# Source-order run sums by products with pick matrices, tile by tile, in a two-layer graph network

## The chip, the cores and the metric

The kernel runs on one core of a Trainium2 chip. The core has TensorE (PE in the profile: products, and transposes as products with the identity), VectorE (DVE), ScalarE (ACT), GpSimd (POOL) and SyncE (SP), the last of which here only issues DMAs. POOL issues the gathers and scatters by index. The metric is the device time of one execution, in microseconds.

## The reference

x has 100000 rows of 128 values, in fp32; 25000 edges go from `src` to `dst` and come sorted by `dst`. Two networks follow each other, each added to x and normalized:

```
alpha = segment_softmax(leaky_relu((xw @ a_i)[row] + (xw @ a_j)[col], 0.2), col, N)
edge_feat = B_inv[:, None] * segment_sum(alpha[:, None] * xw[row], col, N)     # xw = x @ W
out = D_inv[:, None] * segment_sum(alpha[:, None] * edge_feat[col], row, N)    # = hconv(x, W) + b
out1 = prelu(hconv(x, W1, ...), a);  L0 = prelu(hconv(out1, W2, ...) + x, a);  x = layernorm(x + L0)
m = gelu(concat(x[src], edge_attr) @ W1 + b1) @ W2 + b2
L1 = layernorm(x + segment_sum(m, dst)) * gamma + beta;                        x = layernorm(x + L1)
```

`row` is `src` and `col` is `dst`. So each convolution sums over edges of one `dst` (in the order given), then over edges of one `src`, which needs the edges in source order. D is the number of edges of a source, B of a target. Most rows of x have no edge; they are computed by themselves ("bare rows").

## The kernel before, in words

25000 edges are padded to 25088 = 128 x 196. Partition p holds 196 edges that follow one another in the order at hand; `t` counts them, and a chunk is seven `t` (G = 7, C = 28 chunks). A run is a stretch of edges with one key (one source, in the source order); it lies along one partition and may go on in the next. The program is a row of stages with a barrier of all engines between two (`phase`); at each barrier POOL's queue is drained and each semaphore of the stage is cleared by one instruction.

The order of the stages: `indices` (sorting), `gather_dst`, `conv_edges` and `conv_nodes` for layer 0, `first_rows`, `conv_rows` with most of the bare rows (`BareRows`), `conv_edges` and `conv_nodes` for layer 1, `second_rows`, and then the edge network's stages.

`conv_nodes` ends with attention coefficients `coef` for the gathered 128 x 196 edge rows `big` and then calls `running_sums(nc, B, "s", coef, ...)`. In this stage DVE, ACT and POOL multiply rows by their coefficients (`scale_rows` L951, L960), then DVE sums along each run from its end to its start by 130 scans a half (L986), one for each column; column 129 counts the edges. One product on PE (L994) takes over what runs in later partitions hold (`extra`). `running_sums` is also used in target order, which stays.

`first_rows` then takes chunk by chunk, in two overlapped steps. DVE's `fix_step` (L1258) adds `extra` where a run goes on; PE transposes (L1337), ACT copies (L1353), PE multiplies by the second weights `w1s` (L1342); DVE divides by column 129 and adds b1 (reciprocal L1321, L1324), ACT takes the negative part (L1358), DVE applies the PReLU (L1305) and takes two dot products of each row, the scores for the next layer (L1310, L1313); SP stores the chunk into `hidden`. ACT and DVE work from the PSUM banks that PE fills.

`second_rows` has the same front (L1258, L1728, L1733, L1653, L1656) and adds x, which POOL gathers by source (L1816), twice (L1662, L1664): to the convolution, and for the residual. DVE then applies PReLU and sums each row (L1690), ACT takes squares (L132) and roots (L1772, L1773), and DVE normalizes to y (L1671), which SP stores into `mixed`; PE transposes y (L1722) and multiplies by `m1s` (L1739), which ACT copies to `ms` (L1744) and SP stores into `mixed_m`. A second normalization gives the row for sources without an incoming edge (factor L1759, L1702, L1706, squares, roots, L1681, L1683), which POOL scatters to the output (L1835). Four chunks are in work at a time; `turns` writes their interleaving, so that in a turn every engine does its part of chunks c, c-1, c-2 and c-3 in a fixed order. POOL's order is: the seven gathers of chunk c, then the seven scatters of chunk c-3. Buffers alternate by two; `ms` is a single one.

The stages before leave scores by source run; `propagate` (L909 to L913) spreads a value from a run's start over the run.

## Time and profile before

| | us |
|---|---|
| median of 3 runs | 3953.63 (3952.7 to 3956.88) |
| profiled execution | 3952.34 |
| its span, first to last instruction | 3950.6 |

```profile
PE 1248.7 (32%) x3654; PEld 767.0 (19%) x3654; DVE 3095.6 (78%) x13867; ACT 1856.1 (47%) x7210; POOL 2350.3 (59%) x2372
DVE  7875655269979988999887997887886787788775
POOL 7747747767740007777712773477776674277776
PEclk9996555557755557777755775566665555555555
```

The first line is the busy time of each engine, its share of the span and its instructions. The others cut the span in 40 slices of 98.8 us; a digit is the busy share in tenths, and for PEclk the clock that was granted to TensorE, in tenths of its full speed. As the stages are serial, the slices show them in turn: the twelfth to fifteenth hold the first removed stage and `first_rows`, the 25th to 31st the second removed stage and `second_rows`.

### The profile page before, as it was taken

The numbers are of one execution on the slowest core, as the hardware profiler recorded it, in microseconds if no ns is written. First come the engines' busy times: TensorE is split into PE (matmuls) and PEld (weight loads), VectorE is DVE, ScalarE is ACT, GpSimd is POOL, SyncE is SP. The second block draws the span as 40 slices with busy tenths as digits, with TensorE's granted clock in tenths as the row PEclk, the third lists the DMA queues.
The fourth block names the chain that finished last, engine by engine and source line by source line (L and its number), as shares of the span: only waits on it lengthen the run. The fifth ranks groups of instructions, "written<-read, shape, count | busy, mean of one in ns | idle before, by whom it ended". The sixth has DMA issues, their size and how long they took to land. (4 is left out here: it accounts for less than half of the span.)

```text
span 3950.6 us, 40078 instructions
## 1 busy us (share of the span) xinstructions
PE 1248.7 (32%) x3654; PEld 767.0 (19%) x3654; DVE 3095.6 (78%) x13867; ACT 1856.1 (47%) x7210; POOL 2350.3 (59%) x2372
## 2 busy tenths in 40 slices
PE   0011210005503545555401550244443342132221
PEld 0000100002203432222200220243433110122221
DVE  7875655269979988999887997887886787788775
ACT  0001324008841217888730884376665686155553
POOL 7747747767740007777712773477776674277776
PEclk9996555557755557777755775566665555555555
DMA  2213420044510114444304541122222443334332
GB/s 58 61 40 116 135 90 1 1 165 146 149 43 24 57 59 115 131 131 131 109 7 170 151 148 34 49 95 96 93 97 81 135 155 101 36 69 76 72 75 48
DMA packets 131906, 350.73 MB, mean 89 GB/s; under 512 B 49469, under 2 KB 53262, under 8 KB 130008
## 3 DMA queue, kind: packets, MB, share of 16 engines
q0 software_dynamic: 75264, 127.10, 15.8%
q1 hardware_dynamic: 54936, 215.01, 14.7%
q10 hardware_dynamic: 1600, 7.69, 0.5%
q14 instruction: 99, 0.81, 0.1%
q8 instruction: 7, 0.11, 0.0%
HBM read 183.47 MB, written 169.17 MB: 89 GB/s over the span
## 5 line engine op out<-in xcount | busy, mean ns | idle before, releaser
L1190 POOL DMA_INDIRECT big<-sums,s_dstart_i x392 | 374.9, 956 | 267.2 <-POOLq L1113 136.8
L1030 POOL DMA_INDIRECT big<-hidden,src_start_i x196 | 187.7, 958 | 381.3 <-POOLq L1266 321.9
L986 DVE TENSOR_TENSOR_SCAN big<-psum,big 128x99 f32<-128x99 f32 x1300 | 331.5, 339 | 34.9 <-ACT big L960 34.7
L2142 POOL DMA_INDIRECT v_y<-mixed,dst_start_i x196 | 187.8, 958 | 157.5 <-POOLq L938 92.0
L1816 POOL DMA_INDIRECT g_x<-in_x,s_gather x196 | 191.7, 978 | 133.0 <-POOLq L938 71.0
L1835 POOL DMA_INDIRECT out_rows<-g_result,s_scatter x196 | 219.6, 1120 | 77.3 <-issue 55.4
L1155 POOL DMA_INDIRECT back<-record,edge_of x196 | 189.6, 967 | 123.3 <-issue 55.8
L874 POOL DMA_INDIRECT gd_ring<-in_x,dst_gather x196 | 186.0, 949 | 97.4 <-issue 58.5
L1835 POOL DMA_INDIRECT out_rows<-v_result,d_scatter x196 | 196.9, 1005 | 76.9 <-issue 59.8
L1877 POOL DMA_INDIRECT big<-mixed_m,src_start_i x196 | 187.6, 957 | 76.2 <-issue 59.4
L593 POOL DMA_INDIRECT big<-in_x,src_gather x196 | 191.2, 975 | 67.9 <-issue 61.3
L1033 POOL DMA_INDIRECT aj<-hidden_aj,dst_start_i x196 | 187.4, 956 | 59.7 <-issue 59.4
L1511 ACT ACTIVATE zn_below<-psum 125x512 f32<-125x512 f32 (+1 forms) x108 | 49.0, 527 | 343.6 <-PE psum L1564 339.3
L1564 PE MATMUL psum<-zn_x,zn_add_b 126*125 126x512 f32 (+1 forms) x216 | 98.9, 599 | 232.2 <-DMA zn_x<-in_x 225.7
L1575 PE MATMUL psum<-zc_spread,zc_inv_row 128*125 128x512 f32 (+1 forms) x228 | 165.5, 893 | 14.8 <-ACT zc_inv_row L1516 14.8
L1128 DVE SCALAR_TENSOR_TENSOR big<-psum,d_fix,big 128x130 f32 x392 | 102.3, 372 | 75.9 <-PEq L938 75.9
L1575 PE MATMUL psum<-zn_spread,zn_inv_row 128*125 128x512 f32 (+1 forms) x216 | 156.4, 890 | 14.9 <-ACT zn_inv_row L1516 14.9
L2088 PE MATMUL psum<-ident,v_full 128*128 128x128 f32 x196 | 49.2, 429 | 312.3 <-DVE v_full L1258 312.3
L132 ACT ACTIVATE v_junk<-v_z,v_mean 128x128 f32<-128x128 f32 x196 | 75.8, 388 | 144.1 <-DVE v_mean L2051 144.1
L1511 ACT ACT_TABLE_LOAD x1 | 1.3, 1283 | 302.6 <-issue 302.6
L1722 PE MATMUL psum<-ident,g_y 128*128 128x128 f32 x196 | 49.1, 428 | 247.1 <-DVE g_y L1671 247.1
L132 ACT ACTIVATE edge_w<-zc_result,zc_u_mean 125x128 f32<-125x128 f32 x266 | 102.9, 388 | 34.8 <-DVE zc_u_mean L1485 34.8
(537 smaller groups left out, 6749.6 us busy)
## 6 DMA issues: line engine op xcount, KB each, us to landing
sums<-big SPq DMA_DIRECT2D x14, 1848.0 KB, 5.8
zc_x<-in_x SPq DMA_DIRECT2D x38, 625.0 KB
out_rows<-zc_result SPq DMA_DIRECT2D x38, 625.0 KB
zn_x<-in_x SPq DMA_DIRECT2D x36, 625.0 KB
out_rows<-zn_result SPq DMA_DIRECT2D x36, 625.0 KB
hidden<-h_hid SPq DMA_DIRECT2D x28, 462.0 KB, 2.5
x_dst<-gd_ring SPq DMA_DIRECT2D x28, 448.0 KB, 2.5
mixed<-g_y SPq DMA_DIRECT2D x28, 448.0 KB, 2.5
```

The source lines that it names most:

```text
L593: gp.indirect_dma_start(out=B["big"][:, t, 0:D], out_offset=None, in_=B["x"], in_offset=bass.IndirectOffsetOnAxis(ap=B["src_gather"][:, t: ...
L874: gp.indirect_dma_start(out=ring[:, t % RING, :], out_offset=None, in_=B["x"], in_offset=bass.IndirectOffsetOnAxis(ap=B["dst_gather"][:, t ...
L986: nc.vector.tensor_tensor_scan(column, goes_on, column, 0.0, ALU.mult, ALU.add).then_inc(summed, 1)
L1030: gp.indirect_dma_start(out=big[:, t, :], out_offset=None, in_=B["hidden"], in_offset=bass.IndirectOffsetOnAxis(ap=B["src_start_i"][:, t:t ...
L1033: gp.indirect_dma_start(out=aj[:, t:t + 1], out_offset=None, in_=B["hidden_aj"], in_offset=bass.IndirectOffsetOnAxis(ap=B["dst_start_i"][: ...
L1155: gp.indirect_dma_start(out=self.B["back"][:, t, :], out_offset=None, in_=self.B["record"], in_offset=bass.IndirectOffsetOnAxis(ap=self.B[ ...
L1190: gp.indirect_dma_start(out=big[:, t, :], out_offset=None, in_=B["sums"][layer], in_offset=bass.IndirectOffsetOnAxis(ap=B["s_dstart_i"][:, ...
L1575: ins = t.matmul(ps[bank][0:DP, 0:(last - first) * D], self.inv_row[:, :], self.spread[:, first:last, :].rearrange("p g d -> p (g d)"), st ...
L1816: gp.indirect_dma_start(out=xs[c % 2][:, g, :], out_offset=None, in_=B["x"], in_offset=bass.IndirectOffsetOnAxis(ap=B["s_gather"][:, t:t + ...
L1835: gp.indirect_dma_start(out=B["out"], out_offset=bass.IndirectOffsetOnAxis(ap=B[name][:, t:t + 1], axis=0), in_=result[c % 2][:, g, :], in ...
L1877: gp.indirect_dma_start(out=big[:, t, 0:D], out_offset=None, in_=B["mixed_m"], in_offset=bass.IndirectOffsetOnAxis(ap=B["src_start_i"][:, ...
L2142: gp.indirect_dma_start(out=ys[c % 2][:, g, :], out_offset=None, in_=B["mixed"], in_offset=bass.IndirectOffsetOnAxis(ap=B["dst_start_i"][: ...
```

## The change

Both `running_sums` over the source order go. Edges of the source order now lie along the partitions: edge 128 t + p is on partition p, and a tile is the 128 edges of one t. For a tile, DVE builds a 128 x 128 matrix that holds, at (edge, place), the edge's coefficient if its key equals the key at that place (`picks`; the keys of all places come by a broadcast DMA). PE multiplies the tile of `big` with it (`sums`): each place gets its run's sum within the tile, already transposed, so no transposing product is needed. Every edge of a run thus holds the sum, not only its first.

A run that crosses tiles is made whole in an extra, 29th chunk of 2 x 98 places, one for each tile's last run: ACT keeps the first and last column of each tile (`ends`), PE sums the first columns over the tiles that the run goes through (`carry`, by the matrix `over_tiles`), DVE adds the last column (`cross`), and POOL scatters the rows to their places (`scatter_fixed`). That is done twice, at the end of each row stage. `Crossings`, beside the first records in `conv_edges`, prepares this: places, output rows, `over_tiles`, and `share`, 1 over the run's length at each edge, which enters the coefficient, so column 129 and its reciprocal are no longer used.

In `second_rows` x and b2 are added by PE in PSUM (products with the identity and with a row of ones), and x once more by DVE (`add_wide`), which also adds b1 in `first_rows`. POOL gathers x for odd chunks already in `first_rows` (`SourceRows`, stored to `x_src`), and loads them in `second_rows` by one DMA a chunk. The tables `hidden`, `mixed` and `mixed_m` are stored with 512 or 528 bytes in a piece. The propagation of the score moves from `conv_nodes` to the start of `conv_rows`, by way of two tables in memory.

```diff
+FIXED = 2
+TH = T // FIXED
...
+    def degrees(self, dve):
+        nc, B, v, q = self.nc, self.B, self.nc.vector, self.B["orders"]["s"]
+        fin = self.fin = Finished(dve, self.own)
+        count, ones = B["coef"], B["ex"]
+        fin.after(v.memset(ones[:, :], 1.0))
+        v.tensor_tensor_scan(count[:, ::-1], q["next"][:, ::-1], ones[:, ::-1], 0.0, ALU.mult, ALU.add).then_inc(self.counted, 1)
+        dve.wait_ge(self.from_later, 1)
+        fin.after(v.scalar_tensor_tensor(out=count[:, :], in0=q["fix"][:, :], scalar=B["ps"][2][:, 0:1], in1=count[:, :],
+                                         op0=ALU.mult, op1=ALU.add))
+        fin.after(v.reciprocal(count[:, :], count[:, :]))
+        propagate(dve, nc, B, "s", fin, count[:, :], B["share"], B["ai2_s"], self.sent, self.came, 1)
+        dve.sem_inc(self.spread, 1)
...
+        for k in range(n):
+            wait(gp, self.kept[k % 2], 16 * (k // 2))
+            for g in range(G):
+                t = (2 * k + 1) * G + g
+                self.nc.gpsimd.indirect_dma_start(
+                    out=self.ring[k % 2][:, g, :], out_offset=None, in_=self.B["x"],
+                    in_offset=bass.IndirectOffsetOnAxis(ap=self.B["s_gather"][:, t:t + 1], axis=0)).then_inc(self.inn[k % 2], 16)
+            if k >= 1:
+                keep(k - 1)
...
+            fin.after(nc.vector.tensor_tensor(tmp[3][:, :], tmp[3][:, :], B["share"][:, :], ALU.mult))
...
-    running_sums(nc, B, "s", coef, f"sn{layer}_")
...
+    def load_keys(self, sp, c):
+        keys = self.B["sorted_keys"][1 + c * G * P:1 + (c + 1) * G * P].rearrange("(a n) -> a n", a=1).to_broadcast([P, G * P])
+        sp.dma_start(self.keys[c % 2][:, :], keys).then_inc(self.keys_in[c % 2], 16)
...
+    def picks(self, dve, c, pair, slot):
+
+        dve.wait_ge(self.keys_in[slot], pair * 16 + 16)
+        wait(dve, self.summed, c - 1)
+        for g in range(G):
+            at = bass.ds(c * G + g, 1)
+            ins = self.nc.vector.tensor_scalar(self.pick[slot][:, g, :], self.keys[slot][:, g * P:g * P + P],
+                                               self.B["s_key_t"][:, at], self.B["coef"][:, at], ALU.is_equal, ALU.mult)
+        ins.then_inc(self.picked, 1)
+
+    def sums(self, pe, c, slot, banks):
+
+        pe.wait_ge(self.picked, c + 1)
+        for g, out in enumerate(banks):
+            ins = self.nc.tensor.matmul(out, row(self.B["big"][:, bass.ds(c * G + g, 1), 0:D]), self.pick[slot][:, g, :],
+                                        start=True, stop=True)
+        ins.then_inc(self.summed, 1)
...
+    def ends(self, act, c, flipped):
+
+        by_tile = flipped.rearrange("p (g r) -> p g r", r=P)
+        self.nc.scalar.activation(self.first[:, bass.ds(c * G, G)], by_tile[:, :, 0], ACT.Copy)
+        self.nc.scalar.activation(self.last[:, bass.ds(c * G, G)], by_tile[:, :, P - 1], ACT.Copy).then_inc(self.ends_up, 1)
...
+    def carry(self, pe, turned, carried):
...
+            ins = t.matmul(carried[:, 0:T], self.first_rows[:, a, :], self.over[:, a, :], start=a == 0, stop=a == FIXED - 1)
+        ins.then_inc(self.carried, 1)
...
+        out = flipped[:, 0:FIXED * P].rearrange("p (a r) -> p a r", r=P)[:, :, 0:TH]
+        self.nc.vector.tensor_tensor(out, carried[:, 0:T].rearrange("p (a r) -> p a r", r=TH),
+                                     self.last[:, :].rearrange("p (a r) -> p a r", r=TH), ALU.add).then_inc(self.crossed, 1)
...
+def scatter_fixed(gp, table, index, rows, sem):
+    for a in range(FIXED):
+        gp.indirect_dma_start(out=table, out_offset=bass.IndirectOffsetOnAxis(ap=index[0:TH, a:a + 1], axis=0),
+                              in_=rows(a), in_offset=None, bounds_check=table.shape[0] - 1, oob_is_err=False).then_inc(sem, 16)
...
+def add_wide(v, out, banks, other, n):
+    for first, count in ((0, min(n, 4)), (4, n - 4)):
+        if count > 0:
+            bank = banks[first // 4][:, 0:count * D].rearrange("p (g d) -> p g d", d=D)
+            ins = v.tensor_tensor(out[:, first:first + count, :], bank, other[:, first:first + count, :], ALU.add)
+    return ins
...
-                    dve.wait_ge(fixed, c)
-                    fin.after(nc.vector.reciprocal(inverse[other][:, :], full[other][:, :, 129]))
...
-                    for g, o in enumerate(bank_rows(ps, 4 + 2 * other)):
-                        ins = nc.vector.scalar_tensor_tensor(
-                            out=pre[other][:, g, :], in0=o, scalar=inverse[other][:, g:g + 1],
-                            in1=rows_["b1"][:, :], op0=ALU.mult, op1=ALU.add)
-                    ins.then_inc(biased, 1)
+                    add_wide(nc.vector, pre[other], [ps[4 + 2 * other], ps[5 + 2 * other]], wide(rows_["b1"][:, :], G),
+                             tiles(c - 1)).then_inc(biased, 1)
...
-                pe.wait_ge(fixed, c + 1)
-                for g, o in enumerate(bank_rows(ps, 2 * slot)):
-                    ins = nc.tensor.transpose(o, full[slot][:, g, 0:D], B["ident"][:, :])
-                ins.then_inc(turned, 1)
-                pe.wait_ge(copied, c + 1)
+                if tiles(c) == G:
+                    runs.sums(pe, c, slot, bank_rows(ps, 2 * slot))
+                    pe.wait_ge(copied, c + 1)
...
+                    for first, count in ((0, min(n, 4)), (4, n - 4)):
+                        if count > 0:
+                            bank = ps[2 + first // 4][:, 0:count * D]
+                            nc.tensor.matmul(bank, B["ident"][:, :], xs[slot][:, first:first + count, :]
+                                             .rearrange("p g d -> p (g d)"), start=True, stop=False)
+                            nc.tensor.matmul(bank, B["ones"][0:1, :], wide(rows_["b2"][0:1, :], count), start=False, stop=False)
+                    if n == G:
+                        pe.wait_ge(copied, c + 1)
+                    else:
+                        pe.wait_ge(runs.crossed, 1)
+                    for g, o in enumerate(bank_rows(ps, 2)[0:n]):
+                        ins = nc.tensor.matmul(o, flipped[:, g * D:g * D + D], B["w2s"][:, :], start=False, stop=g in (3, n - 1))
+                    ins.then_inc(product, 1)
...
+                    elif c % 2 == 0:
+                        gather(c)
+                    else:
+                        gp.dma_start(xs[1][:, :, :], table[:, c // 2, :, :]).then_inc(x_loaded, 16)
```

On TensorE, in the loop of `second_rows`, the second chunk's front and a whole turn read as follows before: transposes of y (chunk c-2) and of the sums `g_full` (chunk c), then the products with `w2s` (c) and `m1s` (c-2).

```order
L1728 MATMUL psum<-ident,g_full 128x128 x7
L1733 MATMUL psum<-w2s,g_flipped 128x128 x7
L1722 MATMUL psum<-ident,g_y 128x128 x7
L1728 MATMUL psum<-ident,g_full 128x128 x7
L1733 MATMUL psum<-w2s,g_flipped 128x128 x7
L1739 MATMUL psum<-m1s,g_y_flipped 128x128 x7
```

After the change the same place reads (`g_y` is y, `s_space` and `gr_pick` the two pick matrices, `row_b` is b2):

```order
L2040 MATMUL psum<-ident,g_y 128x128 x7
L1506 MATMUL psum<-s_space,big 128x128 x7
L2051 MATMUL psum<-m1s,g_y_flipped 128x128 x7
L2061 MATMUL psum<-g_x,ident 128x512
L2063 MATMUL psum<-row_b,ones 128x512
L2061 MATMUL psum<-g_x,ident 128x384
L2063 MATMUL psum<-row_b,ones 128x384
L2069 MATMUL psum<-w2s,g_flipped 128x128 x7
```

Seven real products stand where seven transposes stood, m1 moved ahead of w2, and four wide products with x and b2 come before w2.

On POOL, the same stage begins as follows before: gathers of x into `g_x` for four chunks, then by turns the scatters of a result and the gathers of a later chunk.

```order
L1816 DMA g_x<-in_x,s_gather 128x128 x28
L1835 DMA out_rows<-g_result,s_scatter 100000x128 x7
L1816 DMA g_x<-in_x,s_gather 128x128 x7
L1835 DMA out_rows<-g_result,s_scatter 100000x128 x7
L1816 DMA g_x<-in_x,s_gather 128x128 x7
```

It begins as follows afterwards (L2171 gathers, L2186 loads from `x_src`, L2208 scatters):

```order
L2171 DMA g_x<-in_x,s_gather 128x128 x7
L2186 DMA g_x<-x_src 128x896
L2171 DMA g_x<-in_x,s_gather 128x128 x7
L2186 DMA g_x<-x_src 128x896
L2208 DMA out_rows<-g_result,s_scatter 100000x128 x7
L2171 DMA g_x<-in_x,s_gather 128x128 x7
L2208 DMA out_rows<-g_result,s_scatter 100000x128 x7
L2186 DMA g_x<-x_src 128x896
L2208 DMA out_rows<-g_result,s_scatter 100000x128 x7
```

Every second group of gathers is one plain DMA; the scatters stay, behind the gathers or the load of a chunk three later.

## Rows read from the trace of the kernel before

**Rows 1.** windows: us, busy time (instructions) of each engine, TensorE clock, DMA share.

```profile
1136.70:1223.00 86.30, 0.81 (x2) 0.50 (x2) 78.66 (x266) 28.15 (x96) 15.72 (x2) 0.50 0.00 0
1223.00:1473.70 250.70, 131.04 (x588) 114.41 (x588) 230.15 (x1263) 53.87 (x84) 0.00 (x0) 0.60 0.13 53
2503.00:3069.50 566.50, 236.54 (x1176) 208.25 (x1176) 436.88 (x1796) 360.86 (x1261) 411.32 (x392) 0.62 0.27 89
```

**Rows 2.** timeline at both removed-stage ends: start us, us, engine, line, idle before.

```profile
2416.51 0.36 DVE L975 COPY psum<-s_next 128x196 f32<-128x196 f32 x1 [1.43 <-PEq L1211]
...
2502.77 0.81 DVE L1643 MEMSET edge_w<- 28x896 f32 x1 [1.37 <-PEq L938]
```

**Rows 3.** timeline of one turn of `first_rows`.

```profile
1329.92 1.15 DVE L1305 SCALAR_TENSOR_TENSOR h_hid<-h_below,drop,h_pre 128x896 f32<-128x896 f32 x1
...
1334.49 0.19 DVE L1321 RECIPROCAL h_inverse<-h_full 128x7 f32<-128x7 f32 x1
...
1336.54 1.94 DVE L1258 SCALAR_TENSOR_TENSOR h_full<-s_extra,s_fix,big 128x130 f32<-128x130 f32 x7
...
1338.39 1.15 DVE L1305 SCALAR_TENSOR_TENSOR h_hid<-h_below,drop,h_pre 128x896 f32<-128x896 f32 x1
...
1338.53 1.76 PE L1337 MATMUL psum<-ident,h_full 128*128 128x128 f32 x7 [2.21 <-DVE h_full L1258]
...
1341.51 3.35 PE L1342 MATMUL psum<-w1s,h_flipped 128*128 128x128 f32 x14 [1.23 <-ACT h_flipped L1354]
```

**Rows 4.** timeline, wide DVE addition from PSUM in the stage of bare rows.

```profile
1550.75 1.61 DVE L1447 TENSOR_TENSOR zc_v<-zc_x,psum 125x512 f32<-125x512 f32 x3
```

**Rows 5.** timeline, DVE at the end of `first_rows` and its successor's start.

```profile
1473.68 0.29 DVE L1427 TENSOR_SCALAR zc_add_b<-ident 126x125 f32<-126x125 f32 x1 [5.54 <-PEq L1266]
```

**Rows 6.** line L1610, the frame of `second_rows`: durations min/median/max, ns.

```profile
L1610 POOLq DRAIN  x43: 41/41/7568, 3055.4 to 3069.1; - x43
L1610 POOLq EVENT_SEMAPHORE_RANGE_CLEAR  x42: 37/38/43, 3063.5 to 3069.2; - x42
```

**Rows 7.** timeline, POOL's first scatter of a chunk in `second_rows`, 24 turns apart.

```profile
2554.38 1.12 POOL L1835 DMA_INDIRECT out_rows<-g_result,s_scatter  x1 [11.14 <-DVE g_result L1683]
...
3010.05 1.02 POOL L1835 DMA_INDIRECT out_rows<-g_result,s_scatter  x1 [0.30 <-issue]
```

**Rows 8.** page, costliest groups: line, operation, count, busy us, mean ns, idle before.

```profile
L1816 POOL DMA_INDIRECT g_x<-in_x,s_gather x196 | 191.7, 978 | 133.0 <-POOLq L938 71.0
L1835 POOL DMA_INDIRECT out_rows<-g_result,s_scatter x196 | 219.6, 1120 | 77.3 <-issue 55.4
```

**Rows 9.** timeline of one turn of `second_rows`.

```profile
2771.30 1.88 DVE L1683 TENSOR_SCALAR g_result<-g_result,g_u_mean,g_u_inv 128x128 f32<-128x128 f32 x7
...
2773.10 0.34 DVE L1690 SCALAR_TENSOR_TENSOR g_v<-g_pre,drop,g_v 128x128 f32<-128x128 f32 x1
...
2774.03 3.36 PE L1733 MATMUL psum<-w2s,g_flipped 128*128 128x128 f32 x14 [1.07 <-ACT g_flipped L1745]
...
2775.32 0.40 ACT L132 ACTIVATE g_pre<-g_v,g_mean 128x128 f32<-128x128 f32 x1 [1.35 <-DVE g_mean L1694]
...
2777.18 1.97 PE L1739 MATMUL psum<-m1s,g_y_flipped 128*128 128x128 f32 x14
...
2778.73 0.40 ACT L132 ACTIVATE g_factor<-g_result,g_u_mean 128x128 f32<-128x128 f32 x1
...
2782.24 0.48 ACT L1745 ACTIVATE g_m<-psum 128x384 f32<-128x384 f32 x1
...
2783.61 1.09 DVE L1662 TENSOR_TENSOR g_pre<-g_pre,g_x 128x896 f32<-128x896 f32 x1 [2.70 <-DMA g_x<-in_x,s_gather]
...
2784.87 1.81 POOL L1835 DMA_INDIRECT out_rows<-g_result,s_scatter  x1 [0.30 <-issue]
```

**Rows 10.** page, DMA issues: count, KB each, median us to landing.

```profile
mixed_m<-g_m SPq DMA_DIRECT2D x28, 448.0 KB, 2.5
...
g_x<-in_x,s_gather POOLq DMA_INDIRECT x196, 2.6
```

More of the change, by code:

```diff
@@ L118, in turns, with tiles @@
             tally.end(pairs, 2 * each)
-    for c in range(n - 2 * unrolled, n + depth):
+    for c in range(warm + 2 * max(pairs, 0), n + depth):
         body(c, c // 2, c % 2, live(c))
+def tiles(c):
+    return FIXED if isinstance(c, int) and c == C else G
 def wait(eng, sem, value):
@@ L197, in program @@
         for o in ("d", "s"):
-            orders[o] = {n: sb(f"{o}_{n}", [P, T]) for n in
-                         ("prev", "new", "same", "next", "runs", "tail", "fix", "start")}
-            orders[o].update({n: sb(f"{o}_{n}", [P, P]) for n in ("from_before", "from_later", "sel_before", "sel_later")})
+            space = sb(f"{o}_space", [P, 8 * T])
+            orders[o] = {n: space[:, k * T:k * T + T] for k, n in
+                         enumerate(("prev", "next", "tail", "fix", "start", "new", "same", "runs"))}
+            orders[o]["space"] = space
+            orders[o].update({n: sb(f"{o}_{n}", [P, P]) for n in ("from_before", "from_later")})
+            if o == "d":
+                orders[o].update({n: sb(f"{o}_{n}", [P, P]) for n in ("sel_before", "sel_later")})
             orders[o].update({n: sb(f"{o}_{n}", [P, 1]) for n in ("has_new",)})
@@ L1066, in _ @@
             fin = Finished(dve, own)
+            if layer == 0:
+                crossings.degrees(dve)
             if layer == 1:
@@ L1239, in _ @@
             def _(pe):
[L1240 to L1242 removed]
+                for a in range(FIXED):
+                    ins = nc.tensor.transpose(ps[2][:, a * TH:a * TH + TH], by_tile[:, a, :], B["ident"][0:TH, 0:TH])
+                ins.then_inc(ai_up, 1)
     if layer == 0:
@@ L1294, in body @@
                 other = 1 - slot
-                if newest:
-                    wait(dve, turned, c - 1)
-                    for g in range(G):
-                        ins = fix_step(nc, B, "s", full[slot][:, g, 0:130], c * G + g)
-                    ins.then_inc(fixed, 1)
+                if newest and tiles(c) == G:
+                    runs.picks(dve, c, pair, slot)
                 if third:
@@ L1673, in body @@
                     ins.then_inc(y_up, 1)
-                if newest:
-                    wait(dve, turned, c - 1)
-                    for g in range(G):
-                        ins = fix_step(nc, B, "s", full[slot][:, g, :], c * G + g)
-                    ins.then_inc(fixed, 1)
+                if newest and tiles(c) == G:
+                    runs.picks(dve, c, pair, slot)
+                if second:
+                    dve.wait_ge(clipped, c)
+                    add_wide(vec, v[other], [ps[2], ps[3]], xs[other], tiles(c - 1)).then_inc(added, 1)
                 if oldest:
@@ L1705, in body @@
                     fin.after(ins)
-                    vec.tensor_tensor(result[slot][:, :, :], result[slot][:, :, :], wide(rows_["beta"][:, :], G), ALU.add)
+                    vec.tensor_tensor(result[slot][:, 0:n, :], result[slot][:, 0:n, :], wide(rows_["beta"][:, :], n), ALU.add)
                     vec.tensor_scalar(u_mean[:, :], u_total[:, :], -1.0 / D, B["beta_mean"][:, 0:1], ALU.mult,
                                       ALU.subtract).then_inc(u_up, 1)
-            turns(dve, C, 3, body, [(fin, 5)])
+                if newest and tiles(c) != G:
+                    dve.wait_ge(product, c)
+                    runs.cross(dve, ps[1], flipped)
+            turns(dve, C + 1, 3, body, [(fin, 4)])
             dve.wait_ge(attr_in, 32)
@@ L1774, in body @@
                                          scale=(1.0 + EPS) / D).then_inc(var_up, 1)
+                if newest and tiles(c) == G:
+                    act.wait_ge(copied, c + 1)
+                    runs.ends(act, c, flipped[:, :])
                 if third:
+                    n = tiles(c - 2)
                     act.wait_ge(u_up, c - 1)
-                    squares(nc, fin, result[slot], u_mean, [factor[:, g, :] for g in range(G)], u_sq)
+                    squares(nc, fin, result[slot], u_mean, [factor[:, g, :] for g in range(n)], u_sq)
                     nc.scalar.activation(u_dev[:, :], u_sq[:, :], ACT.Sqrt, bias=B["eps"][:, 0:1], scale=1.0 / D)\
```

466 lines of the change are left out of this document (351 added, 115 removed).

## Prediction

> **What bounds the kernel now.** I read the table of engines first (VectorE, DVE below, is busy 78% of the span), then the busy time in the stretches that the change touches, then one turn of each loop in the timeline. Stages are separated by a barrier of all engines, so each is costed by itself and the differences add up.
>
> Each removed running-sums stage is a stretch in which DVE works and all others mostly wait: 78.66 of 86.30 us [rows 1]. The second of them runs from 2416.51 to 2502.77 [rows 2].
>
> `first_rows` is bound by DVE: 230.15 of 250.70 us busy [rows 1]. A turn takes 8.47 us (1329.92 to 1338.39, [rows 3]); TensorE stands idle 2.21 us before the transposes and 1.23 us before the products.
>
> `second_rows` is bound by GpSimd (POOL). From chunk 3's first scatter to chunk 27's, 24 turns take 455.7 us, so 18.98 each [rows 7]. A chunk costs POOL seven gathers and seven scatters, each with the 0.30 us of issue behind it: 7 × (0.978 + 0.30) + 7 × (1.120 + 0.30) = 18.9 [rows 8]. DVE waits 2.70 us for the gathered x in each turn [rows 9]; that is the wait that ends last.
>
> **The change part by part.** The profiled execution took 3952.3 us (span 3950.6 and 1.7 around it); the sum is made against it. The median of the runs, 3953.6, is 1.3 above.
>
> *Two running-sums stages go:* 86.3 [rows 1] and 2502.77 − 2416.51 = 86.3 [rows 2], **−172.6**. No work of the two survives outside the loops: the coefficient enters in the pick matrices.
>
> *`first_rows`, a turn.* DVE loses the reciprocal and seven bias steps, 1336.54 − 1334.49 = 2.05. It gains one wide addition of 896 columns from PSUM: by the 1.61 for 1280 columns [rows 4], 1.13. Seven `picks` replace seven fix steps: 1.80 for seven tensor-scalars with two per-partition scalars (2771.30 to 2773.10, [rows 9]) against 1.85 (1336.54 to 1338.39, [rows 3]), so at par. New DVE turn 8.47 − 2.05 + 1.13 − 0.05 = 7.5. On TensorE seven real products replace seven transposes, so the turn there is 3.35 + 1.23 + 3.35 = 7.9 with both products at the slow price of [rows 3], and less at the 1.97 that the same seven products take at the fast clock [rows 9]. I take 7.5: 27 × 0.97 = −26.2. Prologue and crossing step add 1.2.
>
> *`first_rows`, its end.* Before, 5.54 us pass from DVE's end to the next stage [rows 5]. Afterwards: four transposes and a copy (1.6, estimate from [rows 3]), the store of the score lines, 2.5 as a chunk's store [rows 10], six indirect scatters at 1.28, 7.7, with a landing of 2.6 as a gather's [rows 10], a drain of POOL's queue, between 0.04 and 7.57 [rows 6], of which I take 6 as it follows software DMAs directly, and 27 semaphore clears. 41 clears took 3069.2 − 3063.5 = 5.7 [rows 6], so 0.139 each, 3.8 here; 0.5 for the barrier. Together 24.7, thus +19.1. Stage: −26.2 + 1.2 + 19.1 = **−5.9** (from −20 with no drain and a faster start to +3 at 7.9 per turn). POOL's 98 gathers for the odd chunks (98 × 1.28 = 125 us) lie beside DVE's 28 × 7.5 = 210 us, where POOL was idle [rows 1]; only what went beyond the 210 would count.
>
> *`second_rows`, a turn.* POOL's part falls: odd chunks fetch x by one plain DMA. Over two turns, 7 gathers × 1.28, the plain DMA and waits (2.3, estimate) and 14 scatters at 1.32 (undisturbed, as the last of [rows 7]) to 1.42 are 29.7 to 31.1, so 14.9 to 15.6 a turn. What is late next is a ring of DVE and ScalarE (ACT): relu from PSUM 1.08 (as a copy of 896, 384 columns of which take 0.48), addition 1.13, reciprocal and scaling of the result 2.0, v and its mean 2.22 (2773.10 to 2775.32), squares and roots 3.41 (to 2778.73), the two `ends` copies 0.55 (estimate), second squares, root and the copy of m 3.99 (2778.73 to 2782.24 + 0.48), all [rows 9]; with some 0.6 for six handovers (estimate), 15.0.
>
> TensorE comes near it. It now adds x and b2 in PSUM as products: 896 columns each. At the slow price of 3.36 for 896 columns [rows 9], a turn is 1.76 + 5 × 3.36 = 18.5; at 1.97, 10.9.
>
> And x of an even chunk comes late. Its gathers stand on POOL behind the scatters of the result two turns earlier: 7 × 1.32 = 9.2, then 7 × 1.28 = 8.95, then 2.6 to land [rows 10]: 20.75 after the result. Then x, b2 and w2 follow on TensorE, 3 × 3.36 = 10.1 or 3 × 1.97 = 5.9. Available are two turns less the 4.6 from a turn's start to its result (relu, addition, scaling and their handovers). So 2T = 20.75 + 5.9 + 4.6, T = 15.6 at the fast clock; at the slow one 17.7, and the 18.5 of TensorE's own work decides. The granted clock of this stage is 0.62 [rows 1] while TensorE is busy 236.54 of 566.50 us; the busier TensorE of the changed turn should see more of the fast level, so I put it three quarters of the way to it: 15.6 + 0.25 × 2.9 = 16.3. 24 × (16.3 − 18.98) = −64.3. The prologue saves 2; the three turns that empty the pipeline grow by 2.8; six more scatters at the end, 7.7; nine clears, 1.3. Stage **−54.5**.
>
> Behind a wait for a late x on TensorE's queue stand w2 and the next chunk's transposes and sums; ACT's relu waits for w2, and through it the whole ring.
>
> The Trainium skill, SBUF — State Buffer (SBUF: two separate sides), says that a DVE operation with two SBUF inputs and a GpSimd operation that reads SBUF can lock each other out of a shared port pair for a whole instruction. The trace has a scatter of 1.81 beside a DVE addition of two SBUF tensors [rows 9]. By the rule all scatters would stay at their mean of 1.42, not 1.32; T would be 16.7 and the time 10 us more, which the range holds.
>
> *The rest.* `indices` gets three loads by tile, six transposes and six small DVE steps, +2.9; the degrees and crossings of the first records stage lie beside POOL's gathers, but 17 more semaphores are cleared, and two iotas precede, +3. The propagation of scores moves from `conv_attention` (−1.2) to the front of the bare-rows stage, which DVE bounds: a load (2.5 as in [rows 10]), five small steps and six clears, +6.0; +0.3 elsewhere. All are estimates from the lengths of such steps; **+11.0** (5 to 16).
>
> Sum: −172.6 − 5.9 − 54.5 + 11.0 = −222.0; 3952.3 − 222.0 = 3730.3, **3730 us**.
>
> **Rivals.**
> *The ring alone bounds the turn, T = 15.0.* It needs TensorE at the fast level nearly always, and x in time. For it: its new stream has few gaps, and in [rows 9] the products of m1 already ran at 1.97 right after others. Against it: POOL's 14.9 to 15.6 leaves no slack, and each product waits for other engines. 24 × 1.3 less: 3699. By the Trainium skill, TensorE: Matmul & The Clock Gate (Part 1: The HAM clock gate), the slow level is the default and sustained activity lifts it, which would favour this rival; the clock of 0.62 at 42% busy agrees.
>
> *TensorE stays at its slow level, T = 18.5.* For it: w2's products took 3.36 [rows 9] in a loop with 42% of TensorE busy, and a clock of 0.60 in `first_rows` [rows 1] with TensorE more than half busy. Against: the mixture just named. 24 × 2.2 more: 3783. The gain is then that of the two stages alone.
>
> *Slower: the stores of y and m by 512-byte pieces.* A chunk's edges no longer lie side by side in a partition, so each store has 896 pieces where it had 128, and the single buffer of m holds up ACT until its store is through. The other stages leave 172.6 + 5.9 − 11.0 − 9.8 = 157.7 to lose, so slower begins at T = 18.98 + 157.7 / 24 = 25.5, that is 12.7 a store. The nearest row are gathers of 128 pieces of 512 B: seven issued 1.28 apart with 2.6 to land, so 896 pieces take at most 10.3; two such stores are 20.6, short of that. Were they one after another, 7 × 2.6 = 18.2 a store and T = 36.4: 4210 us. Against it: stores of the same bytes land in 2.5 now [rows 10].
>
> **How the numbers follow.** Forecast 0.62, the ring alone 0.17, TensorE slow 0.18, stores 0.03. The forecast's own terms move it by about ±30 (tails, drains, `first_rows`), the two middle rivals lie at 3699 and 3783, so the range is 3680 to 3795. A measurement of this kernel tells about 0.2% from no change, 8 us. Faster has 0.965, same 0.005 and slower 0.03, since all cases but the stores lie far below.
>
> **What would show it.** Right: no scans between the attention steps and the row loops; turns of `first_rows` near 7.5 and of `second_rows` near 16.3, with DVE or TensorE waiting for x on even chunks only; some 25 us between DVE's end in `first_rows` and the next stage. Wrong: `second_rows` turns above 18, the store of m as ACT's releaser, or a stage that the change does not touch moving by more than some us.

## The result and the profile after

The changed kernel takes 3769.93 us (median of 4 runs, 3768.36 to 3771.52), the kernel before 3955.26 (4 runs, 3952.7 to 3958.09): 0.9531 of the time, with a 95% interval of 0.9515 to 0.9548. It is faster by 185 us. 3730 was forecast, and the range 3680 to 3795.

The page of the changed kernel, with the lines shown of the kernel before:

```profile
PE 1378.1 (37%) x4314; PEld 807.1 (21%) x4314; DVE 2845.9 (76%) x13000; ACT 1807.9 (48%) x7178; POOL 2343.7 (62%) x2412
...
DVE  7875663645987968999978896766764888777875
...
POOL 7756764766774537777710775456655772477776
PEclk9996555556777867777755775777775555555555
```

A slice is 94.2 us now. `first_rows` stands in the 13th to 15th, `second_rows` in the 25th to 31st, where DVE has 6 or 7 tenths up to the 30th and POOL, which bounded the stage before, 4 to 6. The stretches themselves, to be read beside [rows 1]:

```profile
1149.83:1390.31 240.48, 125.21 (x798) 112.61 (x798) 205.36 (x1106) 61.17 (x143) 115.97 (x118) 0.81 0.56 164
2336.82:2887.61 550.79, 372.20 (x1616) 249.70 (x1616) 356.82 (x1591) 361.69 (x1362) 313.45 (x316) 0.75 0.40 116
```

The stages are cut at the last semaphore clear of each barrier (in us):

| stage | before | after | difference | forecast |
|---|---|---|---|---|
| two running sums in source order | 86.1 + 86.1 | - | -172.2 | -172.6 |
| `first_rows` | 250.9 | 240.5 | -10.4 | -5.9 |
| `second_rows` | 567.0 | 550.8 | -16.2 | -54.5 |
| `indices` | 299.4 | 300.3 | +0.9 | +2.9 |
| first `conv_edges`: scores, sums, fix | 35.8, 167.0, 71.7 | 40.9, 168.2, 74.4 | +9.1 | +3 |
| second `conv_edges`: scores, sums, fix | 10.0, 86.5, 58.1 | 10.1, 86.1, 60.8 | +2.2 | 0 |
| `conv_nodes`, gathers of both | 265.3, 266.3 | 268.4, 266.4 | +3.2 | +0.3 |
| `conv_nodes`, attention of both | 6.1, 8.4 | 6.5, 6.7 | -1.3 | -1.2 |
| `conv_rows` | 513.4 | 516.5 | +3.1 | +6.0 |
| all others | 1172.3 | 1171.6 | -0.7 | 0 |

One row carries the miss: `second_rows` is 16 us shorter where 54 were expected. Its turns show how. Between the starts of one and the same DVE step (L1996 below), turns of 13.7 and 21.8 us take each other's place all through the stage, 35.5 a pair, so 17.75 a turn where 16.3 was forecast and 18.98 was the time before [rows 7]. POOL, in the timeline of a pair (start us, us, engine, line, operation; in brackets the idle time before, and what ended it):

```profile
2639.61 1.01 POOL L2208 DMA_INDIRECT out_rows<-g_result,s_scatter  x1 [7.50 <-DVE g_result L1998]
...
2647.88 0.99 POOL L2208 DMA_INDIRECT out_rows<-g_result,s_scatter  x1 [0.30 <-issue]
2649.17 0.99 POOL L2171 DMA_INDIRECT g_x<-in_x,s_gather  x1 [0.30 <-DMA out_rows<-g_result,s_scatter]
...
2656.86 0.95 POOL L2171 DMA_INDIRECT g_x<-in_x,s_gather  x1 [0.30 <-issue]
...
2675.15 1.01 POOL L2208 DMA_INDIRECT out_rows<-g_result,s_scatter  x1 [7.55 <-DVE g_result L1998]
```

POOL scatters a result (2639.61 to 2648.9), then gathers x for the next even chunk (2649.17 to 2657.8), scatters the next result at once, and is then idle for 7.55 us, until 2675.15, for the one after: its own work no longer fills the stage. TensorE in the same pair:

```profile
2640.84 1.02 PE L2061 MATMUL psum<-g_x,ident 128*128 128x512 f32 x2
...
2644.53 1.83 PE L2069 MATMUL psum<-w2s,g_flipped 128*128 128x128 f32 x14
...
2659.64 2.05 PE L2061 MATMUL psum<-g_x,ident 128*128 128x512 f32 x2 [4.69 <-DMA g_x<-in_x,s_gather]
...
2666.77 3.36 PE L2069 MATMUL psum<-w2s,g_flipped 128*128 128x128 f32 x14
```

The first two lines belong to an odd chunk, whose x came by one load: x, b2 and w2 take 5.5 us (2640.84 to 2646.36). The others belong to the even chunk. TensorE waits 4.69 us for its x, and then the same products take 10.5 (2659.64 to 2670.13). The granted clock, the third number from the end in these windows (columns as in [rows 1], then GB/s), is the reason: 1.00 of full speed, the fast level, for the odd chunk, and 0.50, the slow one, for the even chunk.

```profile
2640.84:2646.36 5.52, 5.52 (x24) 2.72 (x22) 5.02 (x24) 5.33 (x29) 4.43 (x4) 1.00 0.12 41
...
2654.31:2654.95 0.64, 0.63 (x4) 0.34 (x2) 0.41 (x4) 0.26 (x1) 0.64 (x1) 0.50 1.05 333
...
2659.64:2670.13 10.49, 10.49 (x24) 5.33 (x24) 2.57 (x10) 2.49 (x11) 6.43 (x7) 0.50 0.70 209
```

The middle window is the end of m1, ahead of the wait: here the clock had fallen at 2654.3 already, behind shorter waits of 0.54, 1.18 and 2.00 us. Of the twelve even chunks 4 to 26, it fell 0.6 to 2.1 us ahead of the wait for x in four, and in that wait, or within 0.2 us of its end, in eight.

DVE waits 8.96 us for what follows from the even chunk's products, and its turns from L1996 to L1996 are 21.85 and 13.69:

```profile
2650.39 0.19 DVE L1996 RECIPROCAL g_u_inv<-g_u_dev 128x7 f32<-128x7 f32 x1
...
2671.17 1.16 DVE L1555 TENSOR_TENSOR g_v<-psum,g_x 128x512 f32<-128x512 f32 x2 [8.96 <-ACT g_pre L2090]
2672.24 0.19 DVE L1996 RECIPROCAL g_u_inv<-g_u_dev 128x7 f32<-128x7 f32 x1
2672.47 1.88 DVE L1998 TENSOR_SCALAR g_result<-g_result,g_u_mean,g_u_inv 128x128 f32<-128x128 f32 x7
...
2685.93 0.19 DVE L1996 RECIPROCAL g_u_inv<-g_u_dev 128x7 f32<-128x7 f32 x1
```

So the pair is one chain: scatters 9.6 us, gathers to the start of the last 7.7, landing 2.8, x, b2 and w2 10.5, relu, addition and scaling 4.2 (2670.13 to 2674.35), 0.8 to POOL's next scatter: 35.5 (2639.61 to 2675.15).

In `first_rows` the turn is 7.42 us, where it was 8.47 [rows 3] and 7.5 was forecast. DVE is busy 7.15 us of it, and TensorE takes 1.83 for seven products in most turns:

```profile
1262.57 1.14 DVE L1613 SCALAR_TENSOR_TENSOR h_hid<-h_below,drop,h_pre 128x896 f32<-128x896 f32 x1
...
1269.99 1.14 DVE L1613 SCALAR_TENSOR_TENSOR h_hid<-h_below,drop,h_pre 128x896 f32<-128x896 f32 x1
```

Its end takes 18.7 us from DVE's last step (1371.8, the end of its block) to the next stage, where 24.7 were forecast:

```profile
1374.62 1.02 POOL L1546 DMA_INDIRECT hidden<-h_hid,fix_at  x1 [44.18 <-issue]
...
1382.78 0.96 POOL L1546 DMA_INDIRECT hidden_ai<-h_hid,fix_at  x1 [0.30 <-issue]
...
1391.24 1.00 POOL L1072 DMA_INDIRECT big<-hidden,src_start_i  x1 [7.50 <-POOLq L1562]
```

The six scatters end at 1383.7. The drain was 1.36 us, and not the 6 that I took within the bounds of [rows 6]:

```profile
L1562 POOLq DRAIN  x28: 41/41/1364, 1385.1 to 1390.2; - x28
```

### The profile page after: what moved, and what is told of

Its sections match the earlier page's. It is cut to its first block and busy times, and to the rows that moved or that the text cites. A ratio compares the mean times of both kernels' runs of the same rounds, so it can differ in the third digit from the quotient of the medians.

```text
span 3768.3 us, 40353 instructions
## 1 busy us (share of the span) xinstructions
PE 1378.1 (37%) x4314; PEld 807.1 (21%) x4314; DVE 2845.9 (76%) x13000; ACT 1807.9 (48%) x7178; POOL 2343.7 (62%) x2412
## 5 line engine op out<-in xcount | busy, mean ns | idle before, releaser
L2208 POOL DMA_INDIRECT out_rows<-g_result,s_scatter x196 | 202.3, 1032 | 169.4 <-DVE g_result L1998 107.3
L2208 POOL DMA_INDIRECT out_rows<-v_result,d_scatter x196 | 196.9, 1005 | 77.0 <-issue 57.3
L1018 DVE TENSOR_TENSOR_SCAN big<-psum,big 128x99 f32<-128x99 f32 x780 | 198.9, 339 | 24.4 <-ACT big L992 24.3
L1184 DVE SCALAR_TENSOR_TENSOR big<-psum,d_space,big 128x130 f32 x392 | 106.5, 344 | 77.8 <-PEq L970 76.6
L1356 POOL DMA_INDIRECT xs_ring<-in_x,s_gather x98 | 101.9, 1040 | 87.1 <-DMA x_src<-xs_ring 40.8
L2171 POOL DMA_INDIRECT g_x<-in_x,s_gather x98 | 95.0, 970 | 66.2 <-issue 21.0
L1555 DVE TENSOR_TENSOR g_v<-psum,g_x 128x512 f32<-128x512 f32 (+2 forms) x57 | 32.8, 616 | 134.8 <-ACT g_pre L2090 134.8
```

Source lines behind the costliest of these rows:

```text
L1018: nc.vector.tensor_tensor_scan(column, goes_on, column, 0.0, ALU.mult, ALU.add).then_inc(summed, 1)
L1184: nc.vector.scalar_tensor_tensor(out=row(big[:, bass.ds(t, 1), 0:130]), in0=ps[0][:, 0:130], scalar=q["fix"][:, bass.ds(t, 1)], in1=row(bi ...
L2208: gp.indirect_dma_start(out=B["out"], out_offset=bass.IndirectOffsetOnAxis(ap=B[name][:, t:t + 1], axis=0), in_=result[c % 2][:, g, :], in ...
```

## The experiments

All are edits of the changed kernel. T is the mean turn of `second_rows` over 20 turns in the middle. Of `after`, the changed kernel, T is 17.77 by this measure. The kernel before, run again beside each group of experiments, took 3952 to 3955 us, so a difference of 3 us between two of them tells nothing.

**x1_fill: something to do before the late x.**

```diff
+                    wait(pe, added, c)
+                    if slot == 0 and 4 <= c < C:
+                        for k in range(2):
+                            for o in bank_rows(ps, 2):
+                                nc.tensor.matmul(o, B["ident"][:, :], B["w2s"][:, :], start=True, stop=True)
                     for arrived in (x_in[0:n], [x_loaded])[slot]:
                         pe.wait_ge(arrived, pair * 16 + 16)
-                    wait(pe, added, c)
```

> Fourteen extra products of 128 columns (identity times w2, result thrown away by the next start) stand on TensorE ahead of its wait for an even chunk's x in second_rows. In the changed kernel TensorE idles 4.7 us there and the products of x, b2 and w2 that follow take 10.5 us, at the slow clock. Theory (the pair of turns of 35.5 us is a chain from result over scatters, gathers, landing, those products, back to the result, and the products are slow because TensorE stood idle just before): the products fall to about 5.8, the pair to 30.8, 12 pairs give -56, about 3714 us. Rival (the slow level there has nothing to do with the wait): the extra products run slow too, 6.7 us, end 2 us after x has landed, the pair grows by 2 and the time to about 3794. Rival (POOL's own work bounds the pair): products faster, but the pair not below some 34, about 3750.

Measured: 3741.91 us, 28 less than `after`, T 16.56. Half of what the theory said, and the trace shows fast and slow chunks side by side on TensorE:

```profile
2499.96 3.33 PE L2051 MATMUL psum<-m1s,g_y_flipped 128*128 128x128 f32 x14 [2.33 <-ACT g_y_flipped L2080]
2503.11 3.30 PE L2059 MATMUL psum<-w2s,ident 128*128 128x128 f32 x28
2509.97 2.05 PE L2065 MATMUL psum<-g_x,ident 128*128 128x512 f32 x2 [3.56 <-DMA g_x<-in_x,s_gather]
...
2573.88 3.29 PE L2059 MATMUL psum<-w2s,ident 128*128 128x128 f32 x28
2578.89 1.10 PE L2065 MATMUL psum<-g_x,ident 128*128 128x512 f32 x2 [1.72 <-DMA g_x<-in_x,s_gather]
...
2582.64 1.83 PE L2073 MATMUL psum<-w2s,g_flipped 128*128 128x128 f32 x14
```

Around 2574 the extra products (L2059, 28 records for 14 products) leave 1.72 us of waiting, and x, b2 and w2 take 5.6 us (2578.89 to 2584.47). Around 2503 m1 had been slow already, 3.56 us are left, and they take 10.4. So the idle time ahead of x brings the slow clock in many chunks, and work in its place takes it away, but not with certainty.

**x6_fill_more: more of it.**

```diff
-                        for k in range(2):
+                        for k in range(3):
```

> As x1_fill with 21 products in place of 14, so that TensorE has next to no idle time before an even chunk's x (x1_fill left 1.3 to 3.6 us). Theory (products after a wait run slow, products without one run fast; in the changed kernel 10.3 to 10.5 us after waits of 3.4 us and more, 5.5 us after none): 5.5 to 5.6 us in nearly all even chunks, pairs of about 30.5, T 15.3, about 3711 us. Rival (the shorter waits for ACT before m1 are enough to bring the slow level into the stretch): a mixture as in x1_fill, 3725 to 3742. Rival (the extra products themselves come to hold x up): the pair grows again, over 3742.

Measured: 3728.65 us, T 15.89: within the first rival's 3725 to 3742, though more chunks than in x1_fill are fast. For the twelve even chunks 4 to 26 (from the first product of x to the last of w2, in the timeline of TensorE):

| kernel | wait before x | x, b2 and w2 | mean | fast (under 5.7) | pair |
|---|---|---|---|---|---|
| after | 3.4 to 5.5 | 10.3 to 10.5 | 10.46 | 0 of 12 | 35.5 |
| x1_fill | 1.3 to 3.6 | 5.6 to 10.4 | 7.69 | 4 of 12 | 33.1 |
| x6_fill_more | 0 to 1.2 | 5.5 to 8.5 | 6.27 | 9 of 12 | 31.8 |

The pair shortens by 2.4 and 3.7 where the products shorten by 2.8 and 4.2: most of what the clock takes there, the turn takes. The three chunks of x6_fill_more whose products took 8.2 to 8.5 us had waits of 1.1 us, and two with 5.6 had 1.0 and 1.2: other gaps count too, the rival's point, as the early falls of the clock in the changed kernel say.

**x2_fetch_ahead: x ahead of the scatters.**

```diff
+            fetch(0)
             for c in range(C + 4):
...
                 if c >= 4:
                     scattered_chunk(gp, scattered, z_free, c - 4)
+                if c + 1 <= C:
+                    fetch(c + 1)
                 if 3 <= c < C + 3:
                     scatter_chunk(gp, B, "s_scatter", result, done, scattered, c - 3)
```

> POOL fetches x one chunk ahead: the gathers or the load for chunk c+1 stand before the scatters of chunk c-3 instead of behind them. Theory (chain through the scatters): x is there in time, what bounds is POOL's own 29.7 to 31.1 us a pair, T about 15.2, -24 x 2.55 = -61, about 3709 us. Rival (the scatters that now come 9 us later hold the result buffers, so DVE waits for them instead): T stays at 17 or more, 3750 to 3770. Rival (POOL is loaded by the transfers, not by the order): no change, 3770.

Measured: 3754.56 us, 15 less, T 17.22. The first rival holds. TensorE no longer waits for any x, but DVE now waits for a result buffer (in the waits of DVE over 247 us: in total, times, longest):

```profile
DVE g_result L2017 <- POOLq L2219: 51.5, 14, 6.2
```

The two result buffers come free when the scatters have landed; whoever puts the gathers ahead of the scatters moves the wait from x to these buffers.

**x3_x_last: x at the end of the sum.**

```diff
+                    wait(pe, added, c)
...
+                        nc.tensor.matmul(bank, B["ones"][0:1, :], wide(rows_["b2"][0:1, :], count), start=True, stop=False)
...
+                        nc.tensor.matmul(o, flipped[:, g * D:g * D + D], B["w2s"][:, :], start=False, stop=False)
                     for arrived in (x_in[0:n], [x_loaded])[slot]:
                         pe.wait_ge(arrived, pair * 16 + 16)
-                    wait(pe, added, c)
...
+                        ins = nc.tensor.matmul(bank, B["ident"][:, :], xs[slot][:, first:first + count, :]
+                                               .rearrange("p g d -> p (g d)"), start=False, stop=True)
```

> On TensorE b2 and w2 come first and x last in each chunk of second_rows, so that a late x is followed by 896 columns only (3.7 us at the slow clock) and not by x, b2 and w2 (10.5). Theory (chain): the pair falls by 6.8 to 28.7, below POOL's 29.7 to 31.1, which then bounds it: T about 15.2, about 3709 us. Rival (w2 has to wait for ACT's copy of the sums, so the order on TensorE gains little): pair 33 or more, 3740 to 3770.

Measured: 3710.61 us, 59 less, T 15.41: the time that the theory gave. That POOL's own work then sets the turn, its reason, is not shown, and x9_best below, where POOL has less to do at T 15.35, speaks against it. TensorE, an even chunk and the next odd one (w2, then x):

```profile
2580.86 1.83 PE L2065 MATMUL psum<-w2s,g_flipped 128*128 128x128 f32 x14
2586.59 3.32 PE L2069 MATMUL psum<-g_x,ident 128*128 128x512 f32 x4 [3.90 <-DMA g_x<-in_x,s_gather]
...
2597.97 1.83 PE L2065 MATMUL psum<-w2s,g_flipped 128*128 128x128 f32 x14
2599.63 1.67 PE L2069 MATMUL psum<-g_x,ident 128*128 128x512 f32 x4
```

In this chunk x is late by 3.90 us, and slow, 3.32 for 896 columns against 1.67, but only these 3.3 us follow the wait. In others x is less late, down to no wait at all.

**x4_gather_all: the table of x undone.**

```diff
-                    elif c % 2 == 0:
-                        gather(c)
                     else:
-                        gp.dma_start(xs[1][:, :, :], table[:, c // 2, :, :]).then_inc(x_loaded, 16)
+                        gather(c)
```

> The part with x_src is undone: no gathers in first_rows, all 28 chunks of x gathered in second_rows. Theory: POOL has 7 gathers and 7 scatters a turn again, 7 x (1.28 + 1.32) = 18.2 to 18.9, and the chain over two turns is 35.5 as before, so POOL bounds: T 18.4 to 19, +15 to +30, first_rows unchanged since DVE bounds it: 3785 to 3800 us. Rival (second_rows is bound by TensorE's own work whatever POOL does): T 17.7, 3770.

Measured: 3787.14 us, 17 more, T 18.63, as the theory said. POOL is filled again. `x_src` is thus worth 17 us as the kernel stands: in the traces `second_rows` is 24 us shorter with it, and `first_rows` 2 to 5 longer, which the theory had at nothing (237.6 us without it, 240.0 to 243.0 in the versions with it).

**x7_three_of_four: fewer late chunks.** `SourceRows` gathers for three chunks of four, `second_rows` for the fourth (the store of a gathered chunk also moves behind the third gather of the next, not shown here):

```diff
+        chunks = [c for c in range(C) if c % 4]
...
-                    elif c % 2 == 0:
+                    elif c % 4 == 0:
                         gather(c)
                     else:
-                        gp.dma_start(xs[1][:, :, :], table[:, c // 2, :, :]).then_inc(x_loaded, 16)
+                        gp.dma_start(xs[c % 2][:, :, :], table[:, c // 4 * 3 + c % 4 - 1, :, :])\
+                          .then_inc((x_even, x_loaded)[c % 2], 16)
```

> POOL gathers x for three chunks of four in first_rows (147 gathers instead of 98) and seven chunks only in second_rows; the order on TensorE is that of the change. Theory (only chunks that are gathered in second_rows come late): three turns of four at 13.7 and one at 21.8, T 15.7, -49; first_rows unchanged, since 21 x 9.8 = 206 us of gathers lie beside DVE's 215: about 3721 us. Rival (the gathers in first_rows outlast DVE): first_rows grows by up to 20, 3741. Rival (other transfers than the gathers make the turn of 21.8): nothing gained, 3770.

Measured: 3739.01 us, 31 less, T 16.44; `first_rows` 244.5, 4 longer. TensorE, first product of x of chunks 11 (by the table), 12 (gathered) and 14 (by the table, into the even buffer):

```profile
2521.81 1.02 PE L2062 MATMUL psum<-g_x,ident 128*128 128x512 f32 x2
...
2541.55 2.04 PE L2062 MATMUL psum<-g_x,ident 128*128 128x512 f32 x2 [5.89 <-DMA g_x<-in_x,s_gather]
...
2573.72 1.13 PE L2062 MATMUL psum<-g_x,ident 128*128 128x512 f32 x2 [1.57 <-DMA g_x<-x_src]
```

The gathered chunk waits 5.89 us and goes slow at 2.04; the turns of gathered chunks are 21.6 to 22.8, about as before. The tabled even chunks wait too, 1.1 to 1.7 in five of six, which I had not expected, and go at either speed; their turns are 13.7 to 18.5. With the longer `first_rows`, that is the part of the 49 us that is missing.

**x5_d_tiles: the target order's tables as separate tiles.**

```diff
+            if o == "d":
+                orders[o] = {n: sb(f"d_{n}", [P, T]) for n in names}
```

> The eight tables of the target order are separate tiles again instead of columns of one wide tile; the source order stays as changed. 
Measured: 3765.04 us; the two fix stages take 71.8 and 58.1 us, as the theory said, where the changed kernel has 74.4 and 60.8. The line of this step by its group (count, busy us, mean ns, idle before), in the changed kernel and then in x5_d_tiles, the first of the two stages each:

```profile
L1184 DVE SCALAR_TENSOR_TENSOR big<-psum,d_space,big 128x130 f32 x196 | 53.0, 343 | 75.9 <-PEq L970 75.2 <-issue 0.2
```

```profile
L1187 DVE SCALAR_TENSOR_TENSOR big<-psum,d_fix,big 128x130 f32 x196 | 51.2, 360 | 73.7 <-PEq L973 73.7
```

The 196 steps together are 1.8 us shorter. In the changed kernel the first step after a loop's branch starts 0.37 to 0.45 us after the one ahead and not 0.26, and DVE runs 182 more register operations over the 196 steps.

**x9_best, x10_best_fill, x11_last_fill: together.** x9_best has the edits of x3, x5 and x7. x10_best_fill adds seven extra products ahead of m1's wait for ACT, and x11_last_fill is that without x7:

```diff
+                    wait(pe, m_up, c - 2)
+                    if newest and tiles(c) == G:
+                        for o in bank_rows(ps, 6):
+                            nc.tensor.matmul(o, B["ident"][:, :], B["w2s"][:, :], start=True, stop=True)
                     pe.wait_ge(y_copied, c - 1)
-                    wait(pe, m_up, c - 2)
```

> x7_three_of_four, x3_x_last and x5_d_tiles in one kernel. Theory: POOL then has 12.1 us a turn, x is not waited for, and the ring of DVE and ACT bounds all turns at 13.7 to 14.1: against x3_x_last (3710.6, T 15.4) 24 x 1.5 = -36, and -5 for the target order's tables: about 3670 us. Rival (TensorE, 13 us a turn at a mixed clock, or the stores of 896 pieces bound the turn above 14.5): 3685 to 3700.

Measured: 3701.95 us, T 15.35: near the rival's 3685 to 3700, with a turn above 14.5. `second_rows` has 489.7 us, x3_x_last 491.6. Taking work from POOL brought nothing here. TensorE now runs slow from m1 to x in some turns (m1 and w2):

```profile
2609.36 2.93 PE L2055 MATMUL psum<-m1s,g_y_flipped 128*128 128x128 f32 x14 [2.33 <-ACT g_y_flipped L2081]
...
2615.49 3.35 PE L2069 MATMUL psum<-w2s,g_flipped 128*128 128x128 f32 x14
...
2625.64 2.21 PE L2055 MATMUL psum<-m1s,g_y_flipped 128*128 128x128 f32 x14 [2.27 <-ACT g_y_flipped L2081]
...
2641.96 1.83 PE L2055 MATMUL psum<-m1s,g_y_flipped 128*128 128x128 f32 x14 [2.27 <-ACT g_y_flipped L2081]
...
2645.41 1.83 PE L2069 MATMUL psum<-w2s,g_flipped 128*128 128x128 f32 x14
```

From m1 to m1 the turn is 16.3 where w2 took 3.35 (2609.36 to 2625.64), and 14.5 where it took 1.83 (from 2641.96 on). But TensorE is not all: DVE waits for result buffers, and POOL for the landing of its scatters (over 247 us):

```profile
DVE g_result L2021 <- POOLq L2222: 20.9, 15, 2.3
```

```profile
POOL out_rows L2214 <- DMA out_rows<-g_result,s_scatter: 49.2, 16, 5.6
```

> x9_best with seven extra products (identity times w2, overwritten by the next start) ahead of TensorE's wait for ACT's copy of y in each turn of second_rows. In x9_best TensorE idles there up to 2.3 us, in many turns the slow clock then holds from m1 to the end of x, and those turns take 16.3 us where the others take 13.7 to 14.6 (mean 15.35). Theory (the clock falls in that gap): m1, b2, w2 and x run at the fast clock in most turns, T 13.7 to 14.2, 24 x 1.3 = -31 against 3702, about 3671 us. Rival (the clock falls whatever stands in the gap, or the extra products delay m1): T 15.3 or more, 3700 to 3720.

> x3_x_last with the target order's separate tiles and the same seven extra products, so that POOL gathers every second chunk. Theory (with the clock held, POOL's 28.4 us a pair and the gathers of x bound the pair): T 14.4 to 15.0, from x3_x_last 3710.6 - 5.4 - 24 x 0.7 = about 3688 us. Rival (the late x alone sets x3_x_last's 15.4): T 15.4, 3705.

Measured: 3699.94 us with T 15.1, and 3696.17 us with T 15.23. The clock does stay up (0.91 and 0.92 over the 247 us, 0.83 in x9_best), as the theory said, but the turn hardly falls from x9_best's 15.35, nearer the rivals than the theories. For x10_best_fill the reason is another than its rival gave: the same two waits as in x9_best, of about the same size, are left:

```profile
DVE g_result L2021 <- POOLq L2225: 23.9, 15, 2.6
```

```profile
POOL out_rows L2217 <- DMA out_rows<-g_result,s_scatter: 46.9, 16, 5.3
```

The second are 16 waits of some 3 us, up to 5.3. That scatters and buffers now set the turn is read from these waits; no run takes them away. What holds the landings up, the loads of x in POOL's own queue or other transfers, was not tried and stays open. x11_last_fill lies midway between its theory (3688 us) and its rival (3705): TensorE still waits for gathered x there, 27.0 us in 8 waits. It has the lowest median here, 0.9351 of the kernel before (0.9335 to 0.9366), 74 us under the changed kernel, though x10_best_fill's runs overlap with it.

## Why the prediction was right and where it failed

Of the 185 us, 172 are the two removed stages, which could be read off. For the two row stages together 60 were forecast and 27 came.

*The two running sums.* -172.2 against -172.6; right.

*`first_rows`.* The turn of 7.42 and its cause are right: DVE stays the bound. TensorE ran at 1.83 for seven products in most turns, so the bound of 7.9 from the slow price did not come into play. The end was sized too long, since the drain took 1.36 us and not 6.

*`second_rows`, the step that failed.* The mechanism was forecast: the even chunk's x comes late behind the scatters, and 2T = scatters + gathers + landing + products + 4.6. At the slow clock that sum was 35.4; 35.5 was measured. I took 16.3 for T by placing TensorE three quarters of the way to its fast level, from a mean of the whole stage. The mean did rise, from 0.62 to 0.75. But a mean says nothing of the stretch that counts: the products that the chain goes through are those behind the wait for x, and of twelve such chunks none was fast (10.3 to 10.5 us), while the odd chunks, whose x was there in time, took 5.5 to 6.9 us. x1_fill and x6_fill_more show that idle time ahead of them makes them slow: with products in its place, 4 and 9 of the twelve are fast. How much of it is the wait for x, and how much the shorter waits ahead of it in the turn, is not separated. The Trainium skill, TensorE: Matmul & The Clock Gate (HAM oscillation — how this bites in real kernels), describes a loop that waits for a DMA in each turn, falls back to the slow level in the wait and begins its products there; the trace agrees, at 10.5 against 5.5 us, in eight of the twelve chunks, and in four the clock fell before that wait. I had drawn on another part of that page of the Trainium skill, that sustained activity lifts the clock, and had applied it to the mean of the stage. 24 x (17.75 - 16.3) are 35 of the 38 us by which the stage missed. The rest is its prologue, which grew by 2 us where I had it shrink by 2; its end grew by 11.4, and 11.8 was forecast. The fast price was a little high as well: the 1.97 of [rows 9] was run at a mean granted clock of 0.87, and at 1.00 seven products take 1.83, so the three take 5.5 us and not 5.9.

*The ring of DVE and ACT.* Forecast at 15.0, it takes 13.7 in odd turns, in which it waits for nothing else. Of the difference 0.6 are the handovers, which the terms from start to start already held, and 0.35 the `ends` copies, 0.20 in the trace for 0.55.

*Rivals.* The ring alone was not reached. TensorE's own work at the slow level (18.5) was not what bound, as its sums and m1 ran mostly fast; the time lies near that rival all the same. Of the stores in 512-byte pieces nothing is seen in the changed kernel: neither ACT nor DVE waits for one in the middle of the stage (2464 to 2817). The scatters took 1.03 us in the mean, so 1.33 with the issue behind them, and not the 1.42 that the prediction gives for the case of the shared port; but DVE's two additions of x, both from SBUF before (L1662, L1664), are gone, one to TensorE and one to inputs from PSUM, so that case was not put to the test.

*The rest.* +16.5 against +11.0. 5.4 us were not forecast at all, the two fix stages (x5_d_tiles shows why). The first `conv_edges` pays 5.1 for 17 semaphores and two iotas instead of 3. Some 3.5 us, in the first gathers of `conv_nodes` and in the first target-order sums (168.2 us there), are this profile's own: the other versions have 166.8 and 266 to 267 there. The front of `conv_rows` was 3 cheaper than forecast.

## What to carry to other kernels

Price a product by what TensorE does just before it, not by the mean clock of its stage: behind a long wait in a chain, the slow price is the safer one. In a sum in PSUM, put the operand that arrives late last; that one change of order was worth 59 us here. When an engine is relieved, look for the chain of two turns that goes through its queue, since its length stays though the engine has slack; and moving it past one queue can only help up to the next buffer that is shared (x2_fetch_ahead).

## What the runs showed of the hardware

Waits of 1.1 to 1.7 us on TensorE were followed by products at either clock, waits of 3.4 us and more by products at the lower one in 19 chunks (12 of `after`, one of x1_fill, and six gathered ones of x7_three_of_four). It is not so each time: in x11_last_fill one wait of 4.01 us passed at a granted clock of 1.00, and the product behind it ran its first 1.0 us at 1.00 before the clock fell.

```profile
2701.70 2.35 PE L2075 MATMUL psum<-g_x,ident 128*128 128x512 f32 x4 [4.01 <-DMA g_x<-in_x,s_gather]
```

Once down, the clock stayed at 0.50 in `after` through 10.49 us of products without a gap (2659.64 to 2670.13).

A DVE loop over `[:, t]` of a slice with a fixed column offset runs one register operation more per instruction in the trace than over a tile of its own (182 more for 196 instructions). Within a turn of the loop the instructions still start 0.26 us apart, but at the loop's branch the distance grows: some 0.19 us for each turn of 14 instructions, 2.7 us for 14 turns (74.4 against 71.8 us, and 60.8 against 58.1).
